# Embedding tower on one core: tables loaded as 112 + 13 rows, ids spread to 128 partitions, a re-ordered opening and other places for the look-ups

**Trace summary.** The page is one execution under the profiler, slowest core; times in us unless marked ns, Lnnn a source line. Parts: engine busy times, 40 slices in busy tenths (PEclk is TensorE's granted clock), DMA queues, the critical chain, the costliest instruction groups (busy, mean ns, idle before and its releaser), DMA issues.

```text
span 731.1 us, 25973 instructions
## 1 busy us (share of the span) xinstructions
PE 674.0 (92%) x11864; PEld 424.1 (58%) x11864; DVE 570.3 (78%) x702; ACT 140.5 (19%) x350; POOL 436.9 (60%) x462
## 2 busy tenths in 40 slices
PE   0277889999999999999999999999999999999998
PEld 0155456555666566655765556655665557665556
DVE  2267999779977888779877898779886898778870
ACT  3231112210141112210132112311132111310002
POOL 6777777777777777777767777677727740000000
PEclk9989999999999999999999999999999999999999
DMA  3549300311004110220004110131001000000000
GB/s 114 91 89 281 52 14 15 48 26 15 17 14 59 15 16 15 36 37 16 16 13 58 16 14 16 24 48 15 15 8 16 14 10 4 2 4 2 2 2 1
DMA packets 33007, 23.26 MB, mean 32 GB/s; under 512 B 10029, under 2 KB 31221, under 8 KB 32769
## 3 DMA queue, kind: packets, MB, share of 16 engines
q0 software_dynamic: 14336, 7.37, 9.5%
q1 hardware_dynamic: 18042, 13.65, 6.8%
q10 hardware_dynamic: 520, 0.58, 0.2%
HBM read 21.51 MB, written 0.06 MB: 30 GB/s over the span
## 4 chain that ended last, share of the span: by engine, by line
PE 77%; DVE 15%; DMA 3%; issue 2%; SPq 1%; ACT 1%; DVEq 0%; ACTq 0%
PE Y L507 23%; PE ZL L534 21%; PE ZL L559 12%; PE H L485 9%; DVE prod L738 7%; DVE hot L724 6%; PE Y L515 5%; PE H L471 4%; DVE prod L744 2%; DMA idb<-ids_turned 2%; PE Y L568 1%; SPq L366 1%; DMA ids_turned<-idt 1%; PE Y L577 1%; ACT xcols L644 1%
## 5 line engine op out<-in xcount | busy, mean ns | idle before, releaser
L445 POOL DMA_INDIRECT rows<-tbl,idx x448 | 435.5, 972 | 156.9 <-issue 135.1
L738 DVE TENSOR_TENSOR prod<-Y,xcols 128x1024 f32<-128x1024 f32 x296 | 348.3, 1216 | 65.2 <-PE Y L507 65.2
L534 PE MATMUL ZL<-prod,sel 128*32 128x256 f32 x3200 | 218.9, 382 | 0.3
L507 PE MATMUL Y<-xcols,mats 32*128 32x256 f32 x2880 | 207.3, 400 | 12.0 <-DVE prod L738 6.7
L507 PEld LDWEIGHTS Y<-xcols,mats 32*128 32x128 f32 x2880 | 132.1, 184 | 92.1 <-issue 74.1
L744 DVE TENSOR_TENSOR prod<-Y,xcols 128x1024 f32<-128x1024 f32 x104 | 122.7, 1218 | 47.1 <-PE Y L507 34.7
L644 ACT ACTIVATE xcols<-H 32x256 f32<-32x256 f32 (+2 forms) x223 | 84.0, 377 | 284.5 <-PE H L471 192.0
L534 PEld LDWEIGHTS ZL<-prod,sel 128*32 128x32 f32 x3200 | 93.7, 109 | 68.1 <-issue 23.3
L724 DVE TENSOR_SCALAR hot<-idb,count 125x512 bf16<-125x512 f16 (+1 forms) x272 | 99.8, 427 | 13.4 <-DMA idb<-ids_turned 13.4
L559 PE MATMUL ZL<-z,w_sb 128*32 128x256 f32 x1568 | 105.2, 379 | 0.0
L485 PE MATMUL H<-hot,parts 125*32 125x256 bf16 x2400 | 81.3, 283 | 14.2 <-DVE hot L724 13.3
(11 more groups left out here) (30 smaller groups left out, 77.5 us busy)
## 6 DMA issues: line engine op xcount, KB each, us to landing
rows<-tbl,idx POOLq DMA_INDIRECT x448, 2.4
idb<-ids_turned SPq DMA_DIRECT2D x8, 750.0 KB
w_sb<-w SPq DMA_DIRECT2D x1, 1792.0 KB
mats<-m_wide SPq DMA_DIRECT2D x1, 1152.0 KB
tab<-tbl SPq DMA_DIRECT2D x8, 125.0 KB
mats<-m_wide SPq DMA_DIRECT2D x1, 960.0 KB, 12.4
mats<-m_wide SPq DMA_DIRECT2D x1, 768.0 KB, 4.5
w_sb<-w SPq DMA_DIRECT2D x1, 512.0 KB
```

The source lines that it names most:

```text
L445: pool.indirect_dma_start(out=rows[:, slot, t, D * q:D * (q + 1)], out_offset=None, in_=tables[f], in_offset=bass.IndirectOffsetOnAxis(ap= ...
L507: last = pe.matmul(Y[:, bank, cols], mats[D * r:D * (r + 1), unit_cols(u)], xcols[D * r:D * (r + 1), n % 2, a, :], start=True, stop=True, ...
L534: last = pe.matmul(Z[D * q:D * (q + 1), :], sel[:, GF * (SPAN - 1 - o):GF * (SPAN - 1 - o) + 32], prod[:, (2 * s + q // 2) % PROD, q % 2, ...
L738: dve.tensor_tensor(prod[:, half, :, :].rearrange("p b (u c) -> p (b u) c", c=BLK), Y[:, pair:pair + 2, :].rearrange("p b (u c) -> p (b u) ...
```

**Old kernel.**

| what | value |
|---|---|
| median of 3 runs | 732.07 us |
| the profiled execution's own time | 732.91 us |
| its span in the trace | 731.1 us |
| PE (TensorE matmuls) busy | 674.0 us, 92% |
| DVE (VectorE) busy | 570.3 us, 78% |
| POOL (GpSimd) busy | 436.9 us, 60% |
| ACT (ScalarE) busy | 140.5 us, 19% |
| first `multiply` starts | 56.39 us |
| block 7 ends and the tail begins | 709.65 us |

**Reference program.**

```python
e = jnp.stack([tbl_f[ids[:, f]] for f in range(40)], axis=1)     # 2048 x 40 x 32
z = jnp.einsum('bpd,pde,bpe->bp', e[:, iidx], bilinear_matrices, e[:, jidx])
h = jnp.concatenate([z, dense_ctx], axis=1)
h = jnp.maximum(h @ W_top1 + b_top1, 0.0)
h = jnp.maximum(h @ W_top2 + b_top2, 0.0)
y = h @ W_top3
```

**Change tried.** Six edits:

1. Each hot table is loaded by two DMAs, rows 0 to 111 and rows 112 to 124 of its 125 partitions.
2. `idb` has 128 partitions instead of 125, and `ids_turned` in DRAM is laid out by block, so that the ids of a block for one partition are 3072 values in one piece instead of 12 pieces of 256.
3. SyncE issues the tables of wave 2 after `spread_ids(0)` instead of before the wait for `save_ids`.
4. A half look-up for block 1 may stand in block 0 from step 3 x wave on; in later blocks from step 4 + 7 x wave on (before: 16 + 2 x wave).
5. `hot_steps()` makes places at least 2 steps ahead of their use and 0.9 steps apart (before 1 and 0.38).
6. `z` takes the SBUF space of `tab`, which nothing reads by the time that `z` is written.

```diff
+TAB_ROWS = [(0, 112), (112, HP)]
...
         def hot_open(which):
-            return which[0] <= n or w >= 16 + 2 * which[1]
+            return which[0] <= n or (w >= 3 * which[1] if n == 0 else w >= 4 + 7 * which[1])
...
-        pos = min(used[v] - 1, pos - 0.38)
+        pos = min(used[v] - 2, pos - 0.9)
...
+        with nc.sbuf_tensor("tab", [HP, TAB], F32) as tab:
+            pass
+        z = sb("z", [P, 2, ZT, BLK], F32)
...
-        idb = sb("idb", [HP, 2, len(HOT_FIELDS), BLK], F16)
-        tab = sb("tab", [HP, TAB], F32)
+        idb = sb("idb", [P, 2, len(HOT_FIELDS), BLK], F16)
...
-        ids_turned = nc.dram_tensor("ids_turned", (len(HOT_FIELDS), BATCH), F16, kind="Internal").ap()
+        ids_turned = nc.dram_tensor("ids_turned", (NB, len(HOT_FIELDS), BLK), F16, kind="Internal").ap()
...
             for f in HOT[i]:
-                engine.dma_start(tab[:, TAB_AT[f]:TAB_AT[f] + PER[f] * D],
-                                 tables[f].rearrange("(p t) d -> p (t d)", p=HP)).then_inc(s_tab[i], DMA)
+                src = tables[f].rearrange("(p t) d -> p (t d)", p=HP)
+                for p0, p1 in TAB_ROWS:
+                    engine.dma_start(tab[p0:p1, TAB_AT[f]:TAB_AT[f] + PER[f] * D], src[p0:p1, :]).then_inc(s_tab[i], DMA)
...
-                src = ids_turned[:, n * BLK:(n + 1) * BLK].partition_broadcast(HP)
-                sp.dma_start(idb[:, n % 2, :, :], src).then_inc(s_idb[n % 2], DMA)
+                sp.dma_start(idb[:, n % 2, :, :], ids_turned[n].partition_broadcast(P)).then_inc(s_idb[n % 2], DMA)
...
             load_tables(sp, 0)
-            load_tables(sp, 2)
             sp.wait_ge(s_ids, 1)
-            sp.dma_start(ids_turned[:, 0:BLK], idt[:, 0:BLK]).then_inc(s_idd, DMA)
+            sp.dma_start(ids_turned[0], idt[:, 0:BLK]).then_inc(s_idd, DMA)
             sp.wait_ge(s_idd, DMA)
             spread_ids(0)
+            load_tables(sp, 2)
             load_mats(0)
             load_mats(1)
             sp.wait_ge(s_ids, 2)
-            sp.dma_start(ids_turned[:, BLK:BATCH], idt[:, BLK:BATCH]).then_inc(s_idd, DMA)
+            sp.dma_start(ids_turned[1:NB].rearrange("n j c -> j n c"),
+                         idt[:, BLK:BATCH].rearrange("j (n c) -> j n c", c=BLK)).then_inc(s_idd, DMA)
...
-                    act.wait_ge(s_tab[i], GF * DMA)
+                    act.wait_ge(s_tab[i], GF * len(TAB_ROWS) * DMA)
```

More of the change, by code:

```diff
@@ L287, in tower @@
         dpad = sb("dpad", [P, BT, 32], F32)
-        z = sb("z", [P, 2, ZT, BLK], F32)
         h1 = sb("h1", [P, H1T, BLK], F32)
@@ L723, in one_hot @@
                     if t < per:
-                        last = dve.tensor_scalar(hot[:, v % HOT_RING, q0:q1, :], idb[:, n % 2, GF * i + q0:GF * i + q1, :],
+                        last = dve.tensor_scalar(hot[:, v % HOT_RING, q0:q1, :], idb[0:HP, n % 2, GF * i + q0:GF * i + q1, :],
                                                  count[per][:, t:t + 1], None, ALU.is_equal)
```

**Effect.** Faster: a run takes 2.9% less time than it did.

The changed kernel takes 710.57 us, the median of 4 runs (710.13 to 711.78), against 731.93 us: a ratio of 0.971 (95% interval 0.970 to 0.973). The forecast was 711 us. The profiled execution took 710.23 us with a span of 708.4 us.

What follows compares the result with a forecast made beforehand. Three regimes: opening bound by a DMA chain, block 0 nearly by VectorE, blocks 1 to 6 by TensorE. 732.9 - 18.6 (opening) + 4.9 (block 0) - 7 (blocks 1 to 6) = 712.2, as median 711 us; range 703 to 722.

Steps and rivals of the forecast that it cites:

- Tables: Opening: split tables of waves 0 and 1 land at 7.0 us; casts, before at 13.69, shift by 6.7.
- neither transfer gets wider: Rival, opening: split tables and 128-partition spread use no more DMA engines; 725.4 us, chance 0.03.
- Ids: Opening: ids' write takes 1.8 us, spread to all partitions 4.5 instead of 14.56, landing at 13.1 instead of 33.13.
- Wave 2: Opening: its tables land behind the spread, at 15.0; `ids_fp32` ends at 21.2 instead of 39.75, then all as before.
- The ids of block 1: Behind step 0: issued at 26.5, landed by 31 (41 at old price), asked for at 41.3, so covered.
- Block 0: Net +4.9 us: steps 0 to 10 take 40.8 instead of 29.3, steps 11 to 24 take 40.5 instead of 47.1.
- Blocks 1 to 6: Evenly spread places hide in TensorE's steps where bursts did not: 1.2 us per block, -7 us for six.
- Half clock: Rival, block 0: TensorE's wait in step 1 brings another half-rate stretch, 2.5 us; 714 us, chance 0.18.
- Slower, by the ids of block 1: Rival, behind step 0: VectorE waits for these ids, landing at 68 us, and holds up TensorE; 738 us, chance 0.04.
- Even order gains nothing: Rival, blocks 1 to 6: evenly spaced places cost what the bursts cost; 718.4 us, chance 0.12.
- One source is slow: Rival, opening: one 6 KB source read 128 times takes 14.56 us as before, landing at 23.1; 720 us, chance 0.08.
- Split tables don't help: Rival, opening: two DMAs per table gain nothing, casts from 13.69 as before, shift -13.3; 716.7 us, chance 0.05.

Runs made afterwards that it cites:

- e5: Changed kernel with each hot table again loaded by one DMA of 125 rows; 719.3 us.
- e7: Changed kernel with the ids spread to 125 partitions, in pieces of 6 KB; 720.64 us.
- e12: Kernel before with only the ids' new layout (one piece per block) and their spread to 128 partitions; 721.35 us.
- e6: Changed kernel with the old layout of the ids in DRAM, 12 pieces of 512 bytes, 4096 bytes apart, per partition; 755.18 us.
- e9: Changed kernel with a block's ids in DRAM as 12 pieces of 512 bytes, 544 bytes apart; 712.58 us.
- e8: Changed kernel with the tables of wave 2 issued before the ids' way through DRAM, as before the change; 712.66 us.
- e3: Changed kernel with half look-ups back at their old steps (from 16 + 2 x wave), new spacing of places kept; 705.31 us.
- e2: Kernel before with the two planner edits alone (new look-up steps and new spacing of places); 733.98 us.
- e1: Changed kernel with both planner edits (look-up steps, spacing of places) undone; 712.47 us.
- e4: Changed kernel with the old spacing of places (1 step ahead, 0.38 apart), new look-up steps kept; 720.16 us.
- e11: e3 with 16 extra matmuls into an unused bank, 12 behind the first turn and 4 behind the second; 704.64 us.

**Why the prediction was right, point by point.**

- **What bounds.** The three regimes held: in blocks 1 to 6 only TensorE's gaps moved, not its 495 to 497 us of work. The opening was a chain through DMA; e5, e7 and e12 each move it by their own piece.
- **Tables.** "I take 7.0" for the casts: 8.00. The share rose to 0.98, and e5 shows that the split does it. The Trainium skill's "Don't bother" on two transfers to disjoint partition halves ("DMA: Bandwidth & Descriptors", Rules for kernel authors) didn't hold here: its premise, that one transfer already uses all engines, isn't met by 125 rows, and without the split the kernel is 8.8 us slower. The rule of the same page of the Trainium skill that the prediction cited, engines by the largest divisor, agrees with the 0.40 and 0.98, and with the five packets in flight in e5. The rival that neither transfer gets wider is refuted by the same rows.
- **Ids.** Write 1.90 (1.8 forecast), spread 4.8 (4.5), landed by 13.3. The number was right, one of its reasons was not: the step "Nothing in the trace shows one source as a limit, since five engines explain the old time". Five engines explain part of it: e7, with 125 partitions and 6 KB pieces, takes 10.1 us. e6 has 128 partitions and takes as long as before, and e9 shows that the distance of 4096 bytes was its limit. Either alone keeps more than half of what was lost (10.1 and 14.1 against 4.8 us). That one edit removed both, the second without my knowing, was luck, and so the forecast of the spread came out.
- **Wave 2.** "Say at 15.0": 14.8. The places of the other waves began at 20.94, forecast 21.2. Then something came that I hadn't booked: the first look-up took 5.31 us, so the ids of the other blocks were turned 2 us late, at 23.0, of which 1.3 reached the end of the second look-up. Before, it was the third look-up that took 5.33 us (49.36 in the earlier trace rows); this time that one took 2.83, 2.5 us less, and the turn before it 0.3 less. So from the places of the other waves to the first multiply it took 15.2 instead of 16.6 us, where I had written "From there all is as before". With the 0.3 us above, that is the 1.7 us by which the opening came out better than the sum.
- **The ids of block 1.** "Issued at about 26.5": 30.6, since the late turn held up the write ahead of it by 2 us and that write took 3.7 instead of 1.8. VectorE asked for them at 39.7, and with the spread of 4.8 us they had landed. "Covered, but at the old price only just" was wrong: 30.6 + 14.6 = 45.2 would have been 5.5 us late.
- **Block 0**, +4.9 forecast, +2.6 measured. The step of eight wide and eight narrow instructions was over-sized: 5.19 instead of 6.1 us, since back to back a wide one starts every 0.40 us and a narrow one every 0.26, below the rows they were taken from. Steps 0 to 10 took 39.2 (40.8 forecast), steps 11 to 24 39.8 (40.5). Part of the rest may be where the half clock fell: e5, e8 and e9 took 80.4 to 80.8, close to the forecast of 81.3.
- **Blocks 1 to 6**, -7 forecast, -4.8 measured. The step "I take 1.2 us per block as regained" is right for the spacing (e3: 7.2 us), but I had costed the new look-up steps at nothing. They give back 2.4 us; the traces show it as gaps of TensorE, and why these steps cost is not shown beyond the one wait for products in block 3.
- **How luck had a part.** The errors in block 0 (-2.3) and in blocks 1 to 6 (+2.2) cancel. Against the profiled execution the sum is off by the opening's 1.7 us and little else, 712.2 for 710.2. The median came still nearer, 711.4 for 710.6, because the profiled execution lies 0.3 us below it where before it lay 0.8 above.
- **Rivals.** *Half clock*: it came, from 37.4 to 44.2 us, in the step forecast. It seems to have cost little: TensorE's slow half look-up ended at 43.5, VectorE's burst at 44.9. In place of the 714 us that this rival named, 710.6 were measured. *Slower, by the ids of block 1*: not here, but it is what e2, e7 and e6 show, 3.2 to 4.0 us of VectorE waiting before step 1; in e2 it eats the planner's gain whole. *Even order gains nothing*: refuted by e3 against e1 (495.9 against 503.4) and by the changed kernel against e4 (498.3 against 508.5). *One source is slow*: not so at 6 KB pieces. *Split tables don't help*: refuted by e5, whose first multiply at 44.0 is near the 43.1 that this rival's shift of 13.3 us gives.

**What to carry to other kernels.**

Before you put a slow transfer down to one cause, compare GB/s and DMA share: 0.40 at 127 GB/s (e5) was too few engines, 0.40 at 87 GB/s with 128 partitions (e6) was the layout in DRAM. Each shows the same share, so try each alone. A transfer that is made wider also gets in the way of more: e6's slow spread on all engines cost more in later blocks, where it held up gathers, than in the opening. A planner with two rules should be tried rule by rule: here one paid 7 us and the other cost 4, and they came in one change. Where an engine bounds, compare its gaps and not the length of a block: 7.3, 2.6 and 0.9 us say that e3 leaves next to nothing to win there by order alone. And work that is moved ahead on an in-order engine brings its waits with it; see what it waits for lands earlier by as much.

**What the runs showed of the hardware that I had not expected.**

- A broadcast of the same 6 KB to 128 partitions took 14.1 us when it was read as 12 pieces of 512 bytes that lay 4096 bytes apart, and at most 5.8 us when they lay 544 bytes apart (e6, e9). The slow one also kept nearly all gathers waiting: the second turn's rows came at 24.0 instead of 15.3 us.
- Beside such a spread TensorE stopped three times within a group of matmuls, for 4.88, 4.98 and 4.68 us (e6), and went on 1.2 to 1.5 us after a load of instructions had ended; that it waited for them is inferred.
- The same slow spread to 125 partitions let at least five gather packets pass in every us (before); to 128 it let none pass from 10 to 16 us (e6).
- Keeping TensorE busy for 5.7 us early in the opening took the first look-up from 5.31 to 2.80 us, and a half clock came in the third (e11). The granted clock reads 1.00 over the slow first look-up, so in the opening the granted clock has to be held against the durations of the matmuls.
